# Grouped-query attention: the roots of all queries' squares computed ahead of the batch loop and read back per batch

## What was changed

The 16 heads are squared in the staging buffers as they are moved, the even ones by ScalarE and the odd ones by GpSimd. TensorE sums four heads into four strips of 32 partitions of one PSUM bank, after heads 6, 10 and 14 and once behind the first key units. ScalarE makes the roots of four heads at a time in `rstd_q`, and one row of each strip is stored to DRAM. Each batch's roots, 1024 numbers, are read back by a DMA that spreads them over 128 partitions, once the batch before has used its own. Squares, sums and roots inside the loop go. `STAGES` is 4, `HEADS_PER_STAGE` 4, `STRIP` 32, `Q_UNITS` 2, `WIDE` 512.

```diff
...
 q_rows = nc.dram_tensor("gqa_q_rows", [BATCH, P, H * SEQ], F32, kind="Internal").ap()
+head_squares = [rows_of[:, lo:lo + HEADS_PER_STAGE * WIDE].rearrange("p (h k) -> p h k", h=HEADS_PER_STAGE)
+                for lo in (3 * ROWS, 0)]
+q_roots = nc.dram_tensor("gqa_q_roots", [BATCH, H * SEQ], F32, kind="Internal").ap()
...
+def square_of_head(head):
+    return head_squares[head // HEADS_PER_STAGE % 2][:, head % HEADS_PER_STAGE, :]
...
+        def load_roots(b):
+            sp.dma_start(rstd_q[:, :, :], q_roots[b].rearrange("(u k) -> u k", u=Q_UNITS).unsqueeze(0)
+                         .broadcast_to([P, Q_UNITS, WIDE])).then_inc(q_root_loaded.sem, 16)
         def queries_used(t):
-            sp.wait_ge(q_square_done.sem, q_square_done.at(t, Q_UNITS))
...
             load_positions(positions)
+            sp.wait_ge(q_rope_done.sem, q_rope_done.at(b, Q_UNITS))
+            load_roots(b + 1)
...
                          stage[:, k % 2, :, :]).then_inc(q_stored[k % 2].sem, 16)
+        for k in range(STAGES):
+            sp.wait_ge(q_root_done.sem, q_root_done.at(0, k + 1))
+            sp.dma_start(q_roots[:, k * HEADS_PER_STAGE * SEQ:(k + 1) * HEADS_PER_STAGE * SEQ].rearrange("b (h k) -> h b k", k=SEQ),
+                         rstd_q[0:P:STRIP, k % 2, :].rearrange("h (b k) -> h b k", b=BATCH)).then_inc(q_root_stored[k % 2].sem, 16)
+        for i in range(2):
+            sp.wait_ge(q_root_stored[i].sem, q_root_stored[i].at(0, STAGES // 2))
+        load_roots(0)
...
         sp.sem_inc(ctx_loaded.sem, 16)
+        sp.sem_inc(q_root_loaded.sem, 16)
...
             g.wait_ge(q_summed.sem, q_summed.at(t, u + 1))
-            g.wait_ge(q_root_done.sem, q_root_done.at(t, u + 1))
+            g.wait_ge(q_root_loaded.sem, q_root_loaded.at(t))
...
+        for head in range(1, H, 2):
+            g.wait_ge(odd_moved.sem, odd_moved.at(0, head // 2 + 1))
+            if head >= 2 * HEADS_PER_STAGE:
+                g.wait_ge(q_ss_done.sem, q_ss_done.at(0, head // HEADS_PER_STAGE - 1))
+            else:
+                g.wait_ge(xnT_done[1].sem, xnT_done[1].at(0))
+            g.tensor_tensor(square_of_head(head).rearrange("p (b k) -> p b k", b=BATCH), stage_of(head), stage_of(head),
+                            ALU.mult).then_inc(odd_squared.sem, 1)
...
             a.wait_ge(unit_done.sem, unit_done.at(b, u + 1))
-            if u < KV:
-                a.wait_ge(q_ss_done.sem, q_ss_done.at(b, Q_UNITS))
...
-        def query_squares(t, u):
-            a.activation(query_square(u), q_raw[:, u, :], ACT.Square).then_inc(q_square_done.sem, 1)
-        def query_power(t, u):
-            a.wait_ge(q_ss_done.sem, q_ss_done.at(t, u + 1))
-            a.activation(rstd_q[:, u, :], misc_ps[:, :], ACT.Ln, scale=1.0 / D, bias=eps[:, 0:1]).then_inc(q_log_done.sem, 1)
-            a.wait_ge(q_log_done.sem, q_log_done.at(t, u + 1))
-            a.activation(rstd_q[:, u, :], rstd_q[:, u, :], ACT.Exp, scale=-0.5).then_inc(q_root_done.sem, 1)
+        def square_head(head):
+            a.wait_ge(even_moved.sem, even_moved.at(0, head // 2 + 1))
+            if head >= 2 * HEADS_PER_STAGE:
+                a.wait_ge(q_ss_done.sem, q_ss_done.at(0, head // HEADS_PER_STAGE - 1))
+            a.activation(square_of_head(head).rearrange("p (b k) -> p b k", b=BATCH), stage_of(head),
+                         ACT.Square).then_inc(even_squared.sem, 1)
+        def query_power(k):
+            a.wait_ge(q_ss_done.sem, q_ss_done.at(0, k + 1))
+            if k >= 2:
+                a.wait_ge(q_root_stored[k % 2].sem, q_root_stored[k % 2].at(0, k // 2))
+            a.activation(rstd_q[:, k % 2, :], pv_ps[:, k % 2, :], ACT.Ln, scale=1.0 / D, bias=eps[:, 0:1]).then_inc(q_log_done.sem, 1)
+            a.wait_ge(q_log_done.sem, q_log_done.at(0, k + 1))
+            a.activation(rstd_q[:, k % 2, :], rstd_q[:, k % 2, :], ACT.Exp, scale=-0.5).then_inc(q_root_done.sem, 1)
...
                 a.wait_ge(q_copied.sem, q_copied.at(0, k - 1))
+                a.wait_ge(odd_squared.sem, odd_squared.at(0, (k - 1) * HEADS_PER_STAGE // 2))
...
             move_head(head)
+            square_head(head)
...
         move_head(6)
+        square_head(6)
...
         move_head(8)
+        square_head(8)
         table_cos(0)
-        for head in (10, 12, 14):
+        move_head(10)
+        square_head(10)
+        query_power(0)
+        query_power(1)
+        for head in (12, 14):
             move_head(head)
-        a.wait_ge(q_copied.sem, q_copied.at(0, STAGES))
-        for u in range(Q_UNITS):
-            query_squares(0, u)
-        for u in range(Q_UNITS):
-            query_power(0, u)
+            square_head(head)
+        query_power(2)
+        query_power(3)
...
                     copy_values(VALUES_LAST[1])
-                if j == 1:
-                    a.wait_ge(q_loaded.sem, q_loaded.at(b))
-                    a.wait_ge(ss_done.sem, ss_done.at(b, GROUPS))
-                    a.sem_inc(paused.sem, 1)
-                    for u in range(Q_UNITS):
-                        query_squares(b + 1, u)
-                if j in (4, 7):
-                    query_power(b + 1, (4, 7).index(j))
...
-        def query_sums(t, u):
-            if u >= 1:
-                pe.wait_ge(q_log_done.sem, q_log_done.at(t, u))
-            pe.wait_ge(q_square_done.sem, q_square_done.at(t, u + 1))
-            pe.matmul(misc_ps[:, :], K.ones[:, :], query_square(u), start=True, stop=True).then_inc(q_ss_done.sem, 1)
+        def query_sums(k):
+            if k >= 2:
+                pe.wait_ge(q_log_done.sem, q_log_done.at(0, k - 1))
+            last = (k + 1) * HEADS_PER_STAGE // 2
+            pe.wait_ge(even_squared.sem, even_squared.at(0, last))
+            pe.wait_ge(odd_squared.sem, odd_squared.at(0, last))
+            for n in range(HEADS_PER_STAGE):
+                mm = pe.matmul(pv_ps[STRIP * n:STRIP * n + STRIP, k % 2, :], K.ones[:, 0:STRIP],
+                               square_of_head(k * HEADS_PER_STAGE + n), start=True, stop=True)
+            mm.then_inc(q_ss_done.sem, 1)
...
             mm.then_inc(head_done.sem, 1)
+            if head in (6, 10, 14):
+                query_sums(head // HEADS_PER_STAGE - 1)
...
         moved(H - 1)
-        for u in range(Q_UNITS):
-            query_sums(0, u)
+        query_sums(STAGES - 1)
...
                 weigh(j)
-                if j == 2:
-                    pe.wait_ge(v_copied.sem, v_copied.at(b, len(KEYS)))
-                    query_sums(b + 1, 0)
-                if j == 5:
-                    query_sums(b + 1, 1)
...
                 v.wait_ge(q_stored[k % 2].sem, q_stored[k % 2].at(0, k // 2))
+                v.wait_ge(even_squared.sem, even_squared.at(0, (k - 1) * HEADS_PER_STAGE // 2))
+                v.wait_ge(odd_squared.sem, odd_squared.at(0, (k - 1) * HEADS_PER_STAGE // 2))
...
```

More of the change, by code:

```diff
@@ L1120, in context_gqa @@
         q_loaded = S.dma("q_loaded")
[L1121 to L1124, removed]
+        even_squared = S.sig("even_squared", per=H // 2)
+        odd_squared = S.sig("odd_squared", per=H // 2)
+        q_ss_done = S.sig("q_ss_done", per=STAGES)
+        q_log_done = S.sig("q_log_done", per=STAGES)
+        q_root_done = S.sig("q_root_done", per=STAGES)
+        q_root_stored = [S.dma(f"q_root_stored_{i}", per=STAGES // 2) for i in range(2)]
+        q_root_loaded = S.dma("q_root_loaded")
         q_by_cos_done = S.sig("q_by_cos_done", per=Q_UNITS)
```

## The computation

```python
def _rms_norm(x, w):
    v = jnp.mean(jnp.square(x.astype(jnp.float32)), axis=-1, keepdims=True)
    return (w * (x.astype(jnp.float32) * jax.lax.rsqrt(v + EPS))).astype(x.dtype)
...
q = (draft_hidden @ Wq.T).reshape(bsz, draft_len, H, HD)
q = _rms_norm(q, q_norm_w).transpose(0, 2, 1, 3)
kv_in = jnp.concatenate([context_hidden, draft_hidden], axis=1)
k = (kv_in @ Wk.T).reshape(bsz, total_len, KVH, HD)
v = (kv_in @ Wv.T).reshape(bsz, total_len, KVH, HD).transpose(0, 2, 1, 3)
k = _rms_norm(k, k_norm_w).transpose(0, 2, 1, 3)
...
q = _rope(q, draft_position_ids)
k = _rope(k, full_position_ids)
...
scores = jnp.einsum('bhqd,bhkd->bhqk', q, k) * SCALE
probs = jax.nn.softmax(scores, axis=-1)
attn = jnp.einsum('bhqk,bhkd->bhqd', probs, v)
attn = attn.transpose(0, 2, 1, 3).reshape(bsz, draft_len, H * HD)
return attn @ Wo.T
```

## The kernel as it stood

| what | value |
| --- | --- |
| median of 3 runs (lowest, highest) | 1936.25 us (1934.89, 1939.79) |
| the profiled execution: its own time, its span | 1936.37 us, 1934.6 us |
| busy share of the span: TensorE, VectorE, ScalarE, GpSimd | 87%, 65%, 47%, 29% |
| this layer | from about 825 us of the span; eight turns of the loop from about 873 |
| TensorE busy from 936 to 984 us (most of the first walk over the keys) | 48.00 us, granted clock 1.00 |
| VectorE, ScalarE, GpSimd busy in the same 48 us | 30.13, 18.09, 5.05 us |
| TensorE busy from 815 to 872 us (ahead of the loop) | 40.22 us of 57.00, granted clock 0.85 |
| issue of the fourth query store | 865.9 us |
| one logarithm, one exponential of a query root (128x512) on ScalarE | 687, 630 ns |
| positions of the next batch: issue of the two loads in the second turn | 995.0, 995.5 us |

### Its profile

How to read it: one execution, slowest core, us unless ns; L and a number is a source line. 1 busy time by engine, 2 the same in 40 slices (tenths; PEclk the granted TensorE clock), 3 DMA queues, 4 the chain that set the end, 5 groups by cost and what they waited for, 6 DMA issues and landing times. The chain is left out here.

```text
span 1934.6 us, 36419 instructions
## 1 busy us (share of the span) xinstructions
PE 1686.3 (87%) x13588; PEld 1104.7 (57%) x13588; DVE 1266.6 (65%) x2477; ACT 907.1 (47%) x1509; POOL 564.3 (29%) x564
## 2 busy tenths in 40 slices
PE   5788888888966887878999999999999999999477
PEld 3455555555543566433765748476584856758354
DVE  6475376457525676458677686877768677776684
ACT  6456545635633343235536264553636345363223
POOL 6034033313403333007133151512416051241110
PEclk9999999999987997989999999999999999999678
DMA  4764684486364001342112021211202121110200
GB/s 144 174 159 127 134 208 124 111 187 156 102 157 144 9 13 42 128 147 100 47 56 71 31 71 46 88 50 39 88 13 89 46 74 53 38 53 0 74 24 22
DMA packets 100888, 166.39 MB, mean 86 GB/s; under 512 B 16521, under 2 KB 91175, under 8 KB 100010
## 3 DMA queue, kind: packets, MB, share of 16 engines
q1 hardware_dynamic: 67402, 112.07, 17.8%
q10 hardware_dynamic: 33376, 52.79, 12.6%
HBM read 137.07 MB, written 27.77 MB: 85 GB/s over the span
## 5 line engine op out<-in xcount | busy, mean ns | idle before, releaser
L1855 DVE TENSOR_TENSOR gqa_work<-gqa_big_ps,gqa_work 128x512 f32<-128x512 f32 x208 | 140.8, 690 | 121.0 <-PE gqa_big_ps L1647 103.8
L1546 PE MATMUL gqa_big_ps<-gqa_weights_ctxT,gated_weights_wqk 128*128 128x416 f32 (+1 forms) x524 | 201.2, 522 | 4.5 <-DVE gqa_by_sin L1803 4.5
L1667 PEld LDWEIGHTS gqa_pv_ps<-gqa_v,gqa_work 128*128 128x128 f32 x1664 | 199.7, 191 | 7.4 <-ACT gqa_work L1510 3.3
L1667 PE MATMUL gqa_pv_ps<-gqa_v,gqa_work 128*128 128x129 f32 x1664 | 202.2, 275 | 0.0
L1647 PE MATMUL gqa_big_ps<-gqa_q,gqa_k 128*128 128x256 f32 x832 | 198.0, 381 | 1.2 <-DVE gqa_peaks L1831 1.2
L1510 ACT ACTIVATE gqa_work<-gqa_work 128x1024 f32<-128x1024 f32 x104 | 109.9, 1057 | 174.0 <-DVE gqa_work L1855 174.0
L1605 PE MATMUL gqa_pv_ps<-gated_weights_wv,gqa_weights_ctxT 128*128 128x512 f32 x384 | 181.7, 596 | 10.9 <-ACT gqa_v L1440 10.9
L1803 DVE SCALAR_TENSOR_TENSOR gqa_by_sin<-gqa_big_ps,gqa_norm_w,gqa_sin 64x416 f32<-64x416 f32 (+1 forms) x260 | 169.1, 650 | 6.2 <-POOL gqa_k L1338 0.2
L1338 POOL TENSOR_TENSOR gqa_k<-gqa_k,gqa_by_sin 128x416 f32<-128x416 f32 (+1 forms) x128 | 127.4, 995 | 152.5 <-DVE gqa_by_sin L1803 149.6
L1647 PEld LDWEIGHTS gqa_big_ps<-gqa_q,gqa_k 128*128 128x128 f32 x832 | 151.9, 190 | 31.3 <-issue 11.5
L1831 DVE TENSOR_REDUCE gqa_peaks<-gqa_big_ps 128x1 f32<-128x416 f32 (+1 forms) x256 | 133.0, 583 | 37.8 <-PE gqa_big_ps L1627 37.8
(11 more groups left out here) (441 smaller groups left out, 3187.4 us busy)
## 6 DMA issues: line engine op xcount, KB each, us to landing
cross_k_stack<-cross_k_spread ACTq DMA_DIRECT2D x32, 672.0 KB, 14.2
gqa_work<-gqa_rstd_rows SPq DMA_DIRECT2D x24, 832.0 KB, 4.9
cross_k_stack<-cross_k_spread ACTq DMA_DIRECT2D x32, 528.8 KB, 10.1
gqa_weights_ctxT<-in_ctxT SPq DMA_DIRECT2D x7, 1601.0 KB, 6.5
cross_k_spread<-cross_k_parts SPq DMA_DIRECT2D x24, 448.0 KB, 6.2
cross_k_spread<-cross_k_parts SPq DMA_DIRECT2D x24, 352.5 KB, 2.9
gqa_pos<-in_pos SPq DMA_DIRECT2D x10, 800.5 KB, 4.2
gqa_work<-gqa_rstd_rows SPq DMA_DIRECT2D x8, 834.0 KB, 4.1
```

Source lines behind the costliest of these rows:

```text
L1546: mm = pe.matmul(big_ps[:, u % 3, 0:hi - lo], wk[:, m, g * D:(g + 1) * D], ctxT[:, m, lo:hi], start=(m == 0), stop=(m == CH - 1))
L1667: mm = pe.matmul(pv_ps[:, i // 3, i % 3 * 129:i % 3 * 129 + 129], prob[0:n, j % SLOTS, i, :], v_sb[0:n, PLACE[j], i // 2, :], start=(j == ...
L1855: v.tensor_tensor(prob[0:n, j % SLOTS, 4 * half:4 * half + 4, :].rearrange("p i k -> p (i k)"), big_ps[0:n, 2 * (j % 2) + half, :], peak_r ...
```

## On the chip

About level: a run takes 0.47% less time than it did.

The changed kernel takes 1925.78 us (median of 16 runs, 1917.22 to 1932.92), the kernel before 1934.93 us (median of 16, 1925.96 to 1939.79, the three runs above among them). The ratio is 0.9953 with a 95% interval of 0.9940 to 0.9967: 9.1 us less, with an interval from about 6 to 12 us. Runs of one kernel spread over 14 to 16 us, so one execution says little by its total; distances inside a trace repeat far better.

A forecast was written before the change was run, and what follows sets the result against it. TensorE was taken to set the pace in the weighing stage of each batch: 1936.25 - 13.8 for the loop's sums + 8 ahead of the loop = 1930.5, with some more latency 1931.0 us; range 1925.5 to 1936.5 us.

The forecast's parts named there:

- The gain in the loop: Weighing stage of each of eight batches: TensorE loses two sums of query squares, 16 x 0.86 = 13.8 us removed.
- ScalarE's relief is worth nothing: In the loop: ScalarE's squares, logs and exponentials go too, but ScalarE has idle time there; no gain counted.
- The read of roots in each turn costs nothing: In the loop: the 512 KB read ends before the first spread of key roots needs the queue; put at zero.
- The early sums: Ahead of the loop: TensorE gets three rounds of sums between head projections, about 1.1 us each, 3.3 us in all.
- The chain of stores and reads: Ahead of the loop: root stores and the read delay GpSimd's query multiply from 875.5 to about 883.5 us.
- That stretch is a chain from VectorE through GpSimd, so nothing recovers it: Ahead of the loop: VectorE's third-key-unit rotation waits for GpSimd's first add, so the first batch starts about 8 us late.
- some more latency: Ahead of the loop: an allowance raising the summed 1930.5 us to the forecast 1931.0 us.

## Looking back

### Why the prediction held, and the step of it that missed

The main cause: TensorE is never free while a batch walks over its keys, and the change takes two sums of 0.86 us out of every walk. A turn of the loop fell from 113.85 to 112.13 us, 13.8 us in eight batches. About 5.0 us were given back ahead of the loop (5.6 us in the profiled execution, of which 0.6 us are TensorE's clock, which rose later in it; "at the same clock" below means with that taken off), most of them by the three rounds of sums that now stand between the head projections. The difference, 8.8 us, agrees with the measured 9.1 us (interval from about 6 to 12 us). The measured 1925.78 us lies only 0.3 us above the lower end of the forecast range of 1925.5 to 1936.5 us, so that it fell inside is in part luck; the forecast of 1931.0 us was 5.2 us too slow.

- **The gain in the loop** (forecast: 16 sums of 0.86 us, 13.8 us). Right in mechanism and in size. With two such matmuls put back into the changed kernel the turn was 113.85 us again. With the two taken out of the kernel before, and ScalarE's work kept, it was 112.16 us and the kernel took 1918.97 us beside 1932.37 us.
- **ScalarE's relief is worth nothing** (forecast: it has idle time there). Right. With its 3.9 us of squares, logarithms and exponentials put back in each turn, the turn was 112.16 us and the ratio to before 0.9949, where the change itself has 0.9953.
- **The read of roots in each turn costs nothing** (forecast: zero). Right: the turn fell by all of the two sums with the read in it, to 112.13 us, and was 112.16 us in the kernel before with the sums taken out and no such read.
- **The early sums** (forecast: three rounds of 1.1 us, 3.3 us). Right in mechanism, a little small. Four matmuls span 1.07 us, but a round holds up the head projections by 1.19 us, so 3.6 us in all. With the three rounds left out, the last head was moved 3.6 us earlier and the first peak came 3.1 us earlier, counted at the same clock.
- **The chain of stores and reads** (forecast, on the time scale of before: the first root store lands at 874.5 us, roots three and four are there at 877, their stores land by 880, and the query multiply starts at 883.5 instead of 875.5, 8 us later). The chain came step by step as forecast. Counted from the first head projection and put on the same scale, ScalarE went on at 874.35 us, had the roots at 876.94, the read was issued at 878.74 and the multiply started at 883.26, 7.75 us later; 0.6 us of that came from TensorE's clock in that execution. What the forecast didn't have is that the rotations on VectorE, which the same multiply needs, came 5.05 us late as well: 3.6 us by the sums, 0.6 us by the clock, and 0.87 us by VectorE's last copy, which took 1.16 us instead of 0.29 because GpSimd squared a head at the same time (with those squares on ScalarE it took 0.29 us again). So GpSimd waited only 2.65 us for the roots themselves.
- **"That stretch is a chain from VectorE through GpSimd, so nothing recovers it"**. This step failed. The first add of a key unit came 7.75 us late, the fifth 5.82 us and the first peak 5.59 us late. Before the change VectorE had stood idle for 1.97 us ahead of the fifth unit, whose square on ScalarE waited behind a sum on TensorE; after it VectorE took the fifth unit without idle time, so that this idle time took up about 2 us of the delay. With the wait for the roots taken away, and a multiply 0.45 us shorter, the first add came 3.15 us earlier, and the first peak 1.05 us. Counted at the same clock, the first peak was 5.0 us late instead of 8.

The first block shows that idle time in the kernel before, by the timeline: VectorE had finished the fourth unit at 882.42 us and took the fifth at 884.38 us. The second block is the same place in the changed kernel, where the fourth unit ended at 885.32 us and the fifth began at 885.35 us.

```profile
881.10 1.32 DVE L1803 SCALAR_TENSOR_TENSOR gqa_by_sin<-gqa_big_ps,gqa_norm_w,gqa_sin 64x417 f32<-64x417 f32 x2
...
883.83 0.52 ACT L1386 ACTIVATE gqa_square<-gqa_big_ps 128x416 f32<-128x416 f32 x1 [3.80 <-PE gqa_big_ps L1588]
...
884.38 0.65 DVE L1794 SCALAR_TENSOR_TENSOR gqa_k<-gqa_big_ps,gqa_norm_w,gqa_cos 128x416 f32<-128x416 f32 x1 [1.97 <-ACT gqa_square L1386]
```

```profile
884.00 1.32 DVE L1838 SCALAR_TENSOR_TENSOR gqa_by_sin<-gqa_big_ps,gqa_norm_w,gqa_sin 64x417 f32<-64x417 f32 x2
...
885.35 0.65 DVE L1829 SCALAR_TENSOR_TENSOR gqa_k<-gqa_big_ps,gqa_norm_w,gqa_cos 128x416 f32<-128x416 f32 x1
```

So the forecast of 1931.0 us was 5.2 us above the measured 1925.78 us. 3.0 us of that are the delay taken as 8 us where 5.0 us reached the first peak. 1.3 us are the reference: it began from 1936.25 us, the median of three runs, where 16 runs gave 1934.93 us. 0.5 us were added for "some more latency". That leaves 0.4 us, far inside the interval of the measurement.

TensorE's rise to the higher clock moved the head projections by up to 1.5 us from one execution to the next, the change apart. In three executions TensorE had stood idle for 2.5 to 2.7 us just before them, and the clock rose late: the fifteenth weight load came 8.38 to 8.65 us after the first projection. In five it had stood idle for 0.8 us, and that load came after 7.19 to 7.79 us. No run changed that idle time alone, so that it sets the rise isn't shown.

### What to carry to other kernels

Read the gain from the engine that is never idle in that stage: 1.72 us of TensorE a turn came off the time whole, and 3.9 us of ScalarE in the same turn were worth nothing. Work that is hoisted out of a loop lands in a stage with limits of its own, here TensorE once more, so give it a price by that stage's own chain. Before a delay is carried to the end, look some units further down the chain for the first idle time on the engine that is held up; here 2 us of it took back a quarter of the delay.

### What the runs showed of the hardware

- VectorE and GpSimd held each other up. A VectorE copy of 128x256 float32 takes 0.29 us alone and 1.16 us when a GpSimd product has started 0.03 us ahead of it. GpSimd's product of 128x512 takes 1.04 us alone and 2.62 us when VectorE is in an operation of 1.89 us with two tensors from SBUF:

```profile
860.53 1.89 DVE L1757 SCALAR_TENSOR_TENSOR gqa_angle<-gqa_turns,gqa_angle 128x1665 f32<-128x1665 f32 x1
860.69 2.62 POOL L1357 TENSOR_TENSOR gqa_k<-gqa_work 128x512 f32<-128x512 f32 x1 [2.83 <-DVE gqa_work L1794]
```

  The Trainium skill's page "SBUF — State Buffer", section "SBUF: two separate sides", says that the two share a pair of ports under an exclusive lock, which whoever starts first holds for the whole instruction; on VectorE's side it names operations in a 2-port mode, such as a float32 copy within SBUF, and ones with two inputs from SBUF beside a GpSimd operation that reads SBUF. The trace agrees: the copy that started at 864.91 us ended at 866.07 us, just behind the product's end at 865.92 us, and the product above ended at 863.31 us, 0.89 us behind VectorE's operation.

- Four matmuls of 512 float32 columns in four strips of 32 columns took 1.07 us together as eight records, where eight records one after another need 8 x 0.43 = 3.4 us. They held up the projections around them by 1.19 us. The Trainium skill's page "TensorE: Matmul & The Clock Gate", section "Part 3: Packing small matmuls — row/col tiling", says that outputs at PSUM partitions 32 apart let matmuls run at once. The trace agrees, with a factor of 3.2 by their span and 2.9 by what they held up.

- A store of 8 KB that was issued 0.4 us behind one of 1024 KB released its waiter only 4.2 us after its issue (865.30 to 869.50 us), and the read of 512 KB took 4.5 us from its issue to the multiply that waited for it (873.89 to 878.41 us).
